# Attention keys spread per head by 160 small DMAs into a zeroed ring of four, with smaller decay products and a 128-row mask pass

**Profile.** The page is one execution under the profiler, slowest core; times in us unless marked ns, Lnnn a source line. Parts: engine busy times, 40 slices in busy tenths (PEclk is TensorE's granted clock), DMA queues, the critical chain, the costliest instruction groups (busy, mean ns, idle before and its releaser), DMA issues.

```text
span 261.2 us, 3989 instructions
## 1 busy us (share of the span) xinstructions
PE 235.3 (90%) x1427; PEld 162.2 (62%) x1435; DVE 192.1 (74%) x390; ACT 131.6 (50%) x244; POOL 122.3 (47%) x112
## 2 busy tenths in 40 slices
PE   6899977997668998999999898899999999999990
PEld 2344765974424665886885334488877777777770
DVE  2489489989997799534866998475898887766554
ACT  2502944401234444422344388777886577666422
POOL 3159264699953976650103153024576445522003
PEclk9999999999997999555999999999999999999997
DMA  6930000000000000000000021003123123000002
GB/s 245 387 132 0 3 0 1 4 4 0 3 0 0 0 0 3 0 0 1 3 0 3 0 75 46 0 4 120 13 107 123 17 103 123 0 1 3 1 0 80
DMA packets 4311, 10.48 MB, mean 40 GB/s; under 512 B 322, under 2 KB 2628, under 8 KB 4292
## 3 DMA queue, kind: packets, MB, share of 16 engines
q1 hardware_dynamic: 4004, 9.44, 10.8%
q10 hardware_dynamic: 288, 0.79, 0.8%
HBM read 9.70 MB, written 0.52 MB: 39 GB/s over the span
## 4 chain that ended last, share of the span: by engine, by line
PE 65%; DVE 21%; issue 6%; ACT 4%; DMA 2%; POOL 1%; POOLq 0%; DVEq 0%; SPq 0%
PE ps L560 9%; PE ps L562 8%; PE ps L561 8%; PE ps L437 5%; PE ps L591 3%; PE ps L255 3%; PE ps L611 3%; PE ps L427 3%; PE ps L336 2%; DMA xT<-in_xT 2%; PE ps L413 2%; PE ps L358 2%; PE ps L418 2%; PE ps L231 2%; DVE pick L1251 2%
## 5 line engine op out<-in xcount | busy, mean ns | idle before, releaser
L734 POOL TENSOR_TENSOR wl<-ew,wh 128x768 fp32r<-128x768 f32 x16 | 30.0, 1880 | 41.7 <-ACT wh L914 41.7
L1304 DVE TENSOR_TENSOR hid<-sg,ps 128x512 f32<-128x512 f32 x32 | 21.8, 686 | 18.5 <-ACT sg L946 10.2
L231 PE MATMUL ps<-zeros 128*128 128x512 bf16 x95 | 26.9, 404 | 2.9 <-DVE zeros L984 1.2
L1307 DVE TENSOR_TENSOR hid_l<-hid,hid_h 128x512 fp32r<-128x512 f32 x32 | 27.2, 872 | 0.9
L560 PE MATMUL ps<-xh,wh 128*128 128x512 f32 x64 | 25.2, 394 | 0.3 <-ACT xl L920 0.3
L725 POOL TENSOR_TENSOR khead_h<-kbonus,wb 128x512 fp32r<-128x512 f32 x16 | 17.8, 1113 | 15.5 <-PE ps L418 15.4
L562 PE MATMUL ps<-xh,wl 128*128 128x512 f32 x64 | 25.0, 390 | 0.0
L561 PE MATMUL ps<-xl,wh 128*128 128x512 f32 x64 | 24.9, 389 | 0.0
L951 ACT ACTIVATE hid_h<-hid 128x512 fp32r<-128x512 f32 x32 | 20.1, 631 | 4.9 <-DVE hid L1304 4.9
L946 ACT ACTIVATE sg<-ps 128x512 f32<-128x512 f32 x32 | 18.9, 595 | 6.3 <-PE ps L562 6.2
L893 ACT ACTIVATE probT<-ps 128x512 f32<-128x512 f32 x16 | 9.5, 595 | 21.7 <-PE ps L427 21.6
(11 more groups left out here) (192 smaller groups left out, 559.3 us busy)
## 6 DMA issues: line engine op xcount, KB each, us to landing
ew<-in_ew SPq DMA_DIRECT2D x8, 768.0 KB, 4.3
wb<-in_wb SPq DMA_DIRECT2D x1, 858.5 KB, 7.9
wa<-in_wa ACTq DMA_DIRECT2D x1, 581.5 KB, 5.8
xT<-in_xT SPq DMA_DIRECT2D x2, 256.0 KB, 4.4
ctxT<-in_ctxT SPq DMA_DIRECT2D x1, 512.0 KB, 6.2
x_tm<-in_x SPq DMA_DIRECT2D x1, 512.0 KB, 8.5
out<-x SPq DMA_DIRECT2D x4, 128.0 KB, 1.9
w<-in_w ACTq DMA_DIRECT2D x1, 193.5 KB, 3.9
```

The costliest lines, as they stand in the source:

```text
L231: pe.matmul(ps[:, b, :], zeros[:, 0:P], zeros[:], start=True, stop=True)
L734: pool.tensor_tensor(wl[:, e % 3], ew[:, e % WRING], wh[:, e % 3].bitcast(F32), ALU.subtract).then_inc(s["wl_done"], 1)
L1304: dve.tensor_tensor(hid[:, f, :], sg[:, f, :], ps[:, 2 * f + 1, :], ALU.mult).then_inc(s["hid_done"], 1)
L1307: dve.tensor_tensor(hid_l[:, e % 2, f, :], hid[:, f, :], hid_h[:, e % 2, f, :].bitcast(F32), ALU.subtract).then_inc(s["hl_done"], 1)
```

**Old kernel.**

| what | value |
|---|---|
| time of the kernel, median of 3 | 265.79 us |
| span of the profiled execution | 261.2 us |
| TensorE matmul busy | 235.3 us (90%) |
| VectorE busy | 192.1 us (74%) |
| ScalarE busy | 131.6 us (50%) |
| GpSimd busy | 122.3 us (47%) |
| mean granted TensorE clock | 0.949 |
| spread of keys on GpSimd, two groups of 16 x 128x512 | 17.8 + 17.9 us |
| stores of `out` on SyncE's queue, issue to landing, median | 1.9 us |
| chain that ended last, shares | PE 65%, DVE 21%, issue 6%, ACT 4% |

**Task.**

```python
# recurrence: the decay depends on the sequence, the time and the key channel
wd = exp(-exp(w))                         # [B, T, NH=4, DK=16]
o_t = r_t @ S + sum(r_t * bonus * k_t) * v_t
S   = S * wd_t[..., None] + k_t[..., None] * v_t[..., None, :]
# cross-attention, 16 heads of width 8
q = x @ W_Q + b_Q;  k = ctx @ W_K + b_K;  v = ctx @ W_V + b_V
sim  = einsum('bhqd,bhkd->bhqk', q, k) / sqrt(8)
sim  = where(key_padding_mask, finfo.min, sim)
out  = softmax(sim) @ v;  out = out @ W_O + b_O
```

**Patch.** The ring holds four pairs and is zeroed once by GpSimd. Transfers on SyncE's queue copy each head's 8 rows into place: 32 for the first four pairs together, and 32 for each later pair, once the scores that used the ring's place are done. GpSimd's multiplications and `hm8` are gone, and GpSimd takes the second half's `rest_of_queries` from VectorE. The mask pass uses 128 rows, 126 of them zero. `total` is kept once per pair instead of once per pair and head, and `rdecay` has its axes in another order, so that it can be broadcast. Score steps 3 to 15 get one warm-up matmul each. The loads of `ew` are now behind the transfers of keys in SyncE's queue.

```diff
-KRING = 2
+KRING = 4
...
-            mask_row = sa("mask_row", [2, NPAIR, S], BF16)
+            mask_row = sa("mask_row", [P, NPAIR, S], BF16)
...
-            khead_h = sa("khead_h", [P, 2, KRING, XH // 2, S], F32R)
-            khead_l = sa("khead_l", [P, 2, KRING, XH // 2, S], F32R)
+            khead = sa("khead", [P, 2, 2, KRING, XH // 2, S], F32R)
...
-                rdecay = se("rdecay", [P, 2, HP * NH, S])
-                total = [se(f"total{n}", [P, 2, HP * NH, S // n]) for n in LEVELS[:5]]
+                rdecay = se("rdecay", [P, 2, NH, HP, S])
+                total = [se(f"total{n}", [P, 2, HP, S // n]) for n in LEVELS[:5]]
...
+        spread = [sem(f"spread{n}") for n in range(1 + NPAIR - KRING)]
...
+            for term in range(2):
+                sp.wait_ge(s["khead_zeroed"], 4)
+                sp.wait_ge(s["kcl_done" if term else "kch_done"], 1)
+                for h in range(8):
+                    for par in range(2):
+                        rows = slice(64 * par + XD * h, 64 * par + XD * h + XD)
+                        sp.dma_start(khead[rows, term, :, :, h, :].bitcast(F32), (kc_l if term else kc_h)[rows, 0]).then_inc(spread[0], 16)
+            sp.wait_ge(s["kch_done"], 2)
+            sp.wait_ge(s["kcl_done"], 2)
+            for q in range(KRING, NPAIR):
+                sp.wait_ge(s["s_mm"], 2 * (q - KRING) + 2)
+                for term in range(2):
+                    for h in range(8):
+                        for par in range(2):
+                            rows = slice(64 * par + XD * h, 64 * par + XD * h + XD)
+                            sp.dma_start(khead[rows, term, :, q % KRING, h, :].bitcast(F32), (kc_l if term else kc_h)[rows, 1, :, q - HP]).then_inc(spread[1 + q - KRING], 16)
...
+        def rest_of_queries(engine, hf, g, between=None):
+
+            engine.wait_ge(s["qdiag_done"], 2 * hf + g + 1)
+            for par in range(2):
+                rows = slice(64 * par, 64 * par + 64)
+                block = (rows, g, slice(HP * hf, HP * hf + HP), slice(64 * par, 64 * par + 64))
+                mm = engine.tensor_tensor(qdiag_l[block], query[rows, hf, g].rearrange("p (q s) -> p q s", s=S),
+                                          qdiag_h[block].bitcast(F32), ALU.subtract)
+                if between and par == 0:
+                    between(mm)
+            mm.then_inc(s["qrest_done"], 1)
...
-                    rd = rdecay[:, hf, q * NH:(q + 1) * NH, :].rearrange("p h (b two n) -> p h b two n", two=2, n=n)[:, :, :, min(step, 1), :]
+                    rd = rdecay[:, hf, :, q, :].rearrange("p h (b two n) -> p h b two n", two=2, n=n)[:, :, :, min(step, 1), :]
...
-                if g == 0:
-                    pe.wait_ge(s["khead_done"], q + 1)
+                if q < KRING and g == 0 and q == 0:
+                    pe.wait_ge(spread[0], 16 * 2 * XH)
+                elif q >= KRING and g == 0:
+                    pe.wait_ge(spread[1 + q - KRING], 16 * 2 * XH)
                 if i >= 2:
                     pe.wait_ge(s["scen_done"], i - 1)
-                k_h, k_l = khead_h[:, g, q % KRING], khead_l[:, g, q % KRING]
+                k_h, k_l = khead[:, 0, g, q % KRING], khead[:, 1, g, q % KRING]
                 pe.matmul(ps[:, i % 2, :], qdiag_h[:, g, q, :], k_h, start=True, stop=False)
                 pe.matmul(ps[:, i % 2, :], qdiag_h[:, g, q, :], k_l, start=False, stop=False)
                 if i % NPAIR < 2:
                     pe.wait_ge(s["qrest_done"], 2 * (i // NPAIR) + g + 1)
                 pe.matmul(ps[:, i % 2, :], qdiag_l[:, g, q, :], k_h, start=False, stop=False)
-                pe.matmul(ps[:, i % 2, :], const("parsel"), mask_row[:, q, None, :].broadcast_to([2, 8, S]),
+                pe.matmul(ps[:, i % 2, :], const("parsel"), mask_row[:, q, None, :].broadcast_to([P, 8, S]),
                           start=False, stop=True).then_inc(s["s_mm"], 1)
...
+                if 3 <= i < 10 or 13 <= i < 16:
+                    stay_warm(1, 6)
+                elif 10 <= i < 13:
+                    stay_warm(1, 7)
...
+            for term in range(2):
+                pool.memset(khead[:, term, 0].bitcast(F32), 0.0).then_inc(s["khead_zeroed"], 1)
             token_delta(pool, 1)
+            for term in range(2):
+                pool.memset(khead[:, term, 1].bitcast(F32), 0.0).then_inc(s["khead_zeroed"], 1)
             xh = xT[:].rearrange("p (f b) s -> p f (b s)", f=2)
...
                         pool.wait_ge(s["upd_k"], 2 * lv + hf)
-                    tot = total[lv][:, hf].rearrange("p g (b two) -> p g b two", two=2)
+                    tot = total[lv][:, hf].rearrange("p q (b two) -> p q b two", two=2)
                     for par in range(2):
                         rows = slice(64 * par, 64 * par + 64)
                         kd = kdecay[rows, hf, :, 64 * par:64 * par + 64].rearrange("p q (b two n) -> p q b two n", two=2, n=n)[:, :, :, 0, :]
-                        tk = tot[rows].rearrange("p (q h) b two -> p q h b two", h=NH)[:, :, 0, :, 1]
+                        tk = tot[rows][:, :, :, 1]
...
             for hf in range(2):
                 pool.wait_ge(s["kch_done"], hf + 1)
-                link(pool.tensor_tensor(kc_l[:, hf], kc[:, hf], kc_h[:, hf], ALU.subtract))
-            for hf in range(2):
-                for q in range(HP):
-                    if hf == 0 and q >= 2:
-                        h2 = q - 2
-                        pool.wait_ge(s["x1T_mm"], h2 + 1)
-                        pool.tensor_tensor(x1[:, h2], x1[:, h2], const("b_O")[:, None, :].broadcast_to([P, HP, D]), ALU.add).then_inc(s["x1b_done"], 1)
-                    if HP * hf + q >= KRING:
-                        pool.wait_ge(s["s_mm"], 2 * (HP * hf + q - KRING) + 2)
-                    for g in range(2):
-                        for keys, spread in ((kc_h, khead_h), (kc_l, khead_l)):
-                            kq = keys[:, hf, g, q, None, :].broadcast_to([P, 8, S])
-                            mm = pool.tensor_tensor(spread[:, g, q % KRING], kq, const("hm8")[:, :, None].broadcast_to([P, 8, S]), ALU.mult)
-                    mm.then_inc(s["khead_done"], 1)
+                pool.tensor_tensor(kc_l[:, hf], kc[:, hf], kc_h[:, hf], ALU.subtract).then_inc(s["kcl_done"], 1)
+            for hf in range(2):
+                pool.wait_ge(s["x1T_mm"], hf + 1)
+                pool.tensor_tensor(x1[:, hf], x1[:, hf], const("b_O")[:, None, :].broadcast_to([P, HP, D]), ALU.add).then_inc(s["x1b_done"], 1)
+            pool.wait_ge(s["x1b_done"], 2)
+            for g in range(2):
+                rest_of_queries(pool, 1, g, link)
+                pool.wait_ge(s["qrest_done"], 3 + g)
             for hf in range(2):
                 inverse_deviation(1, hf)
...
                 act.wait_ge(s["expw_done"], hf + 1)
-                for h in range(NH):
-                    tt = total[0][:, hf].rearrange("p (q h) s -> p q h s", h=NH)[:, :, h, :]
-                    mm = act.activation(tt, expw[:, hf, :].rearrange("p (q s) -> p q s", s=S), ACT.Exp, scale=-1.0)
-                mm.then_inc(s["tot_ready"], 1)
+                act.activation(total[0][:, hf].rearrange("p q s -> p (q s)"), expw[:, hf, :], ACT.Exp, scale=-1.0).then_inc(s["tot_ready"], 1)
 
             decays(0)
...
             link(dve.memset(attT[:], 0.0))
+            link(dve.memset(mask_row[:], 0.0))
             dve.wait_ge(ld_c, 32)
-            link(dve.tensor_scalar(mask_row[:], key_mask[:], MASKED, None, ALU.mult))
+            link(dve.tensor_scalar(mask_row[0:2], key_mask[:], MASKED, None, ALU.mult))
             slot = [0, 3, 1, 2, 0]
...
                 rps = bank(hf, 3)[:, 0:HP * S].rearrange("p (q s) -> p q s", s=S)
-                dve.tensor_tensor(rdecay[:, hf].rearrange("p (q h) s -> p q h s", h=NH), rps[:, :, None, :].broadcast_to([P, HP, NH, S]),
-                                  const("hm4")[:, None, :, None].broadcast_to([P, HP, NH, S]), ALU.mult).then_inc(s["rx_ready"], 1)
+                dve.tensor_tensor(rdecay[:, hf], rps[:, None, :, :].broadcast_to([P, NH, HP, S]),
+                                  const("hm4")[:, :, None, None].broadcast_to([P, NH, HP, S]), ALU.mult).then_inc(s["rx_ready"], 1)
 
             def gate_of(hf):
...
                     dve.wait_ge(s["upd_t"], 2 * (lv - 1) + hf + 1)
-                tot = total[lv][:, hf].rearrange("p g (b two) -> p g b two", two=2)
+                tot = total[lv][:, hf].rearrange("p q (b two) -> p q b two", two=2)
...
-                        tt = total[lv][:, hf].rearrange("p g (b two) -> p g b two", two=2)[:, :, :, 0]
-                        dve.tensor_tensor(rd, rd, tt[:, :, :, None].broadcast_to([P, HP * NH, S // (2 * n), n]), ALU.mult).then_inc(s["upd_r"], 1)
+                        rd = rdecay[:, hf].rearrange("p h q (b two n) -> p h (q b) two n", two=2, n=n)[:, :, :, 1, :]
+                        tt = total[lv][:, hf].rearrange("p q (b two) -> p (q b) two", two=2)[:, None, :, 0, None]
```

(20 more changed lines are left out.)

**Effect.** The kernel now needs 18.8% more time.

The changed kernel took 315.31 us (median of 4 runs, 313.54 to 321.77), the kernel before 265.51 us (median of 4, 263.01 to 266.62). The ratio is 1.188, with a 95% interval of 1.1782 to 1.1979.

What follows compares the result with a forecast made beforehand. The prediction took TensorE to set the pace in cross-attention, with SyncE's transfers delaying the last keys. It summed 265.8 us before, 7 us for attention ending later and 3 us for a lower clock to about 275 us, range 259 to 291.

Steps and rivals of the forecast that it cites:

- the price of one transfer: SyncE's queue, key copies: each transfer costs a fixed 0.43 us or so, whatever its size.
- The term: Issuing keys for the last four pairs on SyncE's queue: 128 transfers of 0.43 us, 55 us.
- the forecast 144.5 us: End of cross-attention: near 144.5 us, 7 us later than the 137.5 us of the kernel before.
- When the scores begin: Cross-attention: scores begin 6 us earlier, pair 0's score step ending at about 76.5 us instead of 82.7.
- The gains: Before the scores: 5 us from VectorE work relieved of GpSimd's spreads, 1 us from smaller decay products.
- After the last landing: End of cross-attention: about 10.5 us from having the last pair's keys to the last output, as before.
- its 3 us for the clock: TensorE after its waits of some 8 us per pair: 3 us allowed for a lower clock afterwards.
- The way to the other side: SyncE's transfers issue in 0.25 us or less, clock holds, 6 and up to 10 us gained: near 252 us; faster 0.22.

**Why the prediction was right about the mechanism and wrong about the size.**

**The cause.** The forecast was slower, 275 us in a range of 259 to 291, because 128 transfers issued one after another on SyncE's queue would hold the scores of the last four pairs. That is what happened, and it is the whole loss: the kernel took 315.31 us against 265.51 us before, its last keys landed at 174.7 us after 93.6 us of nothing but issuing, and with the spread of keys put back on GpSimd, all else of the change kept, it took 253.7 us. With the same bytes in half as many transfers it took 278.03 us.

**The step that failed: the price of one transfer.** It was put at 0.43 us "whatever its size", from a mask load of 0.37 us and a load of half a megabyte at 0.40 us. Size indeed does not matter: copies with twice the bytes took the same 0.73 us from one to the next. But both of these were loads from HBM, and the keys are copied from SBUF to SBUF. Those occupy the queue 0.69 us each, with 0.04 us between. In a run with extra copies of seven forms, the form of the change took 0.69 us and up from SBUF and 0.30 us from HBM, and all the forms from SBUF to SBUF, whatever their rows and pieces, lay between 0.53 and 0.85 us. The stores of `out`, from SBUF to HBM, held the queue only 0.40 to 0.49 us, so the higher price goes with both ends lying in SBUF; a store of the form of the change was not tried, and why the price differs is open. The term was 55 us in the sum and 93.6 us in the trace, 38.6 us of the 50.1 us by which attention ended later in the profiled execution than the forecast 144.5 us. The other errors are smaller.

**When the scores begin.** Forecast: pair 0's scores done at 76.5 us, 6 us earlier than before. Measured: 80.05 us, 2.6 us earlier. The gains were nearly there, 5.7 us from the five mixtures named below to pair 0's scores: the four normalisations, for one, fell from 2.75 to 1.12 us once GpSimd no longer spread keys beside VectorE. What was left out is the zeroing of the ring. GpSimd now fills four tiles of 128x2048 at 2.6 to 11.3 us, next to VectorE's first work; timeline of the changed kernel (start us, us, engine, line, what):

```profile
2.57 3.55 POOL L695 MEMSET khead<- 128x2048 f32 x2
...
4.79 1.36 DVE L239 TENSOR_SCALAR delta<-xT 128x8 f32<-128x8 f32 x1
...
6.27 2.36 DVE L1021 SCALAR_TENSOR_TENSOR lerp<-delta,w,xT 128x512 f32<-128x512 f32 x2
7.16 0.69 POOL L239 TENSOR_SCALAR delta<-xT 128x8 f32<-128x8 f32 x1
7.79 3.54 POOL L698 MEMSET khead<- 128x2048 f32 x2
```

In the kernel before:

```profile
5.11 0.17 DVE L223 TENSOR_SCALAR delta<-xT 128x8 f32<-128x8 f32 x1
```

The edge column of `delta`, eight numbers per partition, takes VectorE 1.36 us here and took 0.17 us before; the first `lerp`, a mix of neighbouring tokens, waits behind it, starting at 6.27 us instead of 5.40. The first matmul that needs it starts at 7.89 us instead of 6.30 us, and the first matmuls then take longer: their four records take 3.75 us where two by two they took 1.10 and 1.13 us. The chain's stretch of 20 matmuls that build the five mixtures so starts at 15.98 us instead of 12.93 us, 3.0 us lost at the start that the sum did not have. With the zeroing kept and the transfers gone the edge column still took 1.33 us, so the transfers are not what slows it; that the zeroing causes all of the 3.0 us was not tried by itself.

**After the last landing.** Forecast: 10.5 us to the end of attention, as before. Measured: 19.8 us (174.8 to 194.6), with matmuls of 512 columns 0.43 us apart instead of the 0.23 us seen at full clock. Without the transfers, at a granted clock of 1.00, the same stretch took 11.0 us, so nearly all of the excess goes with the clock. The granted clock fell to 0.50 in 140 to 160 us, where TensorE was busy 8.5 of 20 us, and averaged 0.56 from 180 to 200 us. The prediction saw that TensorE would wait some 8 us per pair, but put its 3 us for the clock behind attention, not into it. Behind attention hardly anything changed, though the experts' weights were now loaded later: 125.1 us to the end against 123.7 us before.

**The sum with measured terms.** 80.05 + 93.6 + 1.1 (from the end of the last issue to the first matmul that uses its keys) + 19.8 gives 194.6 us, where the forecast had 76.5 + 55 + 2 + 10.5, which is 144.0 us and was carried on as 144.5.

**The way to the other side.** It was named as transfers that issue in 0.25 us or less, so that the keys come in time and TensorE's clock holds, with about 252 us. The transfers did not do that. A time of that size came by another way: with the spread back on GpSimd, attention ran at a granted clock of 1.00 from 90 us on, where four score steps of the kernel before ran at 0.50, and the kernel took 253.7 us. How much of that the change gave is open, for the kernel before itself took 254.91 us in the one of seven runs in which its mean granted clock was 0.981.

**Issuing against moving.** Each copy of 4 KB held the queue 0.69 us; the last landed 1.1 us after its issue ended, and in 140 to 160 us the DMA engines were busy 3%. The Trainium skill, page "DMA: Bandwidth & Descriptors", section "Issuing engines are not separate DMA queues", says that the time a sequencer takes to initiate a DMA is usually small relative to the DMA itself. This trace shows a case in which it is not small.

**What to carry to other kernels.**

Price a row of small transfers by their number times the issue time of the same kind of transfer, between the same two memories, and set that against the time between the moment when the buffer is free and the moment when the data is wanted: here 32 x 0.73 = 23.3 us per pair, against some 5 us of score steps at full clock. Copies that are issued ahead, under other work (the first 32, before 75.6 us), cost nothing on the path; copies that wait for a ring place set the pace once their issuing takes longer than the work that it should hide behind. Here four multiplications of 1.05 us per pair on GpSimd, which could keep up with the score steps, beat 32 copies.

**What the runs showed of the hardware that was not expected.**

- A copy from SBUF to SBUF held SyncE's queue 0.53 to 0.85 us in a run with forms of 8, 16 and 128 rows, of one and two pieces, and of 2 to 64 KB; the strided form of 8 rows from HBM held it 0.30 us, loads from HBM at the start of the changed kernel 0.35 to 0.44 us, and stores from SBUF to HBM 0.40 to 0.49 us.
- Beside the zeroing of tiles on GpSimd a tiny VectorE operation took 1.36 us instead of 0.17 us.
- After each wait for keys, of 8.7 to 16.5 us, TensorE came back with matmuls of 512 columns 0.43 us apart, where they had been 0.23 us apart before the first wait. A stretch of 20 us in which it was busy 8.5 us had a granted clock of 0.50 (1.2 GHz).
